# An attention layer with mixture of experts: the output projection as three fp32r products of high and low parts

## The chip, the cores and the metric

The kernel runs on one core of a Trainium2 chip. The metric is the device time of one execution in microseconds, the median of several runs. Engines: PE (TensorE), DVE (VectorE), ACT (ScalarE), POOL (GpSimd), and SP, which issues transfers.

## The reference

A gated cross-attention block and a top-2 mixture of 8 experts, for 8 batches of 256 tokens of width 256 and 120 keys per batch, 16 heads of 16. Cut to what matters:

```python
u = einsum('hbqd,hbkd->hbqk', q, k) * scale / sqrt(16)
attn = softmax(where(mask, -inf, tanh(u) * exp(log_C)))
out = moveaxis(einsum('hbqk,hbkd->hbqd', attn, v), 0, -2).reshape(query.shape)
x = x + tanh(g_xattn) * (out @ W_out.T)          # the projection
xn = layernorm(x)
top_w, top_idx = top_k(xn @ W_gate, 2)
for e in range(8):
    y_e = gelu(xn @ W_in[e] + b_in[e]) @ W_out[e] + b_out[e]
x = x + tanh(g_ffn) * sum_e combine[e] * y_e
```

The queries are layernorm(x), keys and values are the context. All is fp32.

## The kernel before, in words

The program has two halves. The first is a software pipeline over the batches, b = 0 to 7, written as step(b) for b = 0 to 9 on each engine; the second loops over the experts and, in each, over tiles of 256 token slots (19 in all), whose rows the first half has sent to a DRAM table by indirect DMA. Each engine runs its own instruction stream in the order of its code; semaphores tie them.

In step(b) PE turns the queries of batch b+1 (L865), makes the rest of the scores of batch b (L890), spreads the inverse sums of batch b-1 over the heads' rows (spread, L928, into RB), makes the gate logits of batch b-2 (gate, L960), a last group of scores, the projection of batch b-1 (project, L938), the first half of the values of batch b (L908 sums, L917 values), the rank of batch b-2 (L971, L972), the first scores of batch b+1, the transpose of the normalised rows of batch b-1 (turn_xn2, L865) and the second half of the values (in step 7 ahead of turn_xn2).

DVE in step(b): reciprocal of the softmax sums of b-1 (L575), high and low part of the keys of b+1 (L560, L562), low part of the queries (L568), attend (L581: att_t, the head outputs transposed, times RB), the choice of the top 2 experts for batch b-2 (L607 to L625), the normalised x of batch b+2 (L551), a piece of the first expert's weight split in steps 3 to 7 (L663, L666, L670 twice, L675), the residual of b-1 (L587, which reads the projection from PSUM), its statistics (L535, L539), the slots of b-2 (L632 to L654), the normalised rows of b-1 (norm2, L597, which waits for POOL's rstd, L324), and the statistics of b+3. ACT makes tanh (L444), exp (L454), copies of PSUM (L429, L437, L468) and the exp of the gap between the two gate logits (L462).

The projection multiplies att_t by W_out transposed, wo_sb, both fp32, into the bank AT, which the gate logits of the batches share. So project waits for attend and for the top-2 indices of the batch before, which are read out of AT:

```python
pe.wait_ge(att_done, b + 1)
if b >= 1:
    pe.wait_ge(topi_done, b)
```

keep_values on ACT (L437) writes att_t from AV, once the projection of the batch before has read it (proj_done). The products of scores and experts are made in fp32r already, as three products of a high and a low part: high times high, high times low, low times high. An fp32 product of 256 columns stands in the trace as two records, an fp32r one as one. The functions that the diff touches follow.

Of the kernel before, what the change touches and what calls it, by code (L numbers as in the profile page):

```python
# [6 lines left out]
def flamingo_layer(nc, x, keys_dram, vals_dram, mask_cols, scalars, wo_t, w_gate, w_in, b_in,  # L7
                   w_out, b_out, out):
    f32 = mybir.dt.float32
    f32r = mybir.dt.float32r  # L10
# [4 lines left out]
    ALU = mybir.AluOpType  # L15
# [3 lines left out]
    P = 128  # L19
    B, S, D = x.shape  # L20
# [3 lines left out]
    DC = D // P  # L24
# [35 lines left out]
    with ExitStack() as stack:  # L60
        first_half = stack.enter_context(ExitStack())

        def sb(name, shape, dt=f32, until=stack):
            return until.enter_context(nc.sbuf_tensor(name, shape, dt))

        def sem(name):
            return stack.enter_context(nc.semaphore(name))
# [50 lines left out]
        start = sb("start", [P, E])  # L118
# [25 lines left out]
        q_t = pair_of(lambda i: sb(f"q_t{i}", [P, 2, DC, S], f32r, until=first_half))  # L144
        inv_sum = sb("inv_sum", [P, P], until=first_half)
        att_t = sb("att_t", [P, DC, S], until=first_half)
        xn2_t = sb("xn2_t", [P, DC, S], until=first_half)
        wo_sb = sb("wo_sb", [P, DC, D], until=first_half)
        first_half.close()
        w_in_sb.append(sb("w_in_sb1", [P, 2, DC, F], f32r))  # L150
        w_out_sb.append(sb("w_out_sb1", [P, 2, FC, D], f32r))
# [11 lines left out]
        AT = bank[:, 5, :]  # L163
# [15 lines left out]
        def sems(*names):  # L179
            return [sem(n) for n in names]  # L180

        x_in = [sem(f"x_in{c}") for c in range(len(LOADS))]
        scal_in, mask_in, wo_in, wg_in, bias_in = sems("scal_in", "mask_in", "wo_in", "wg_in", "bias_in")
# [8 lines left out]
        sc_done, tanh_done, exp_done, sums_done, av_done, inv_done, rb_done, att_done = sems(  # L192
            "sc_done", "tanh_done", "exp_done", "sums_done", "av_done", "inv_done", "rb_done", "att_done")
        sel_done, pay_done, av_kept = sems("sel_done", "pay_done", "av_kept")
        proj_done, x2_done, bn2_done, mv2_done, ve2_done, rstd2_done, xn2_done = sems(
            "proj_done", "x2_done", "bn2_done", "mv2_done", "ve2_done", "rstd2_done", "xn2_done")
        t2_done, xn2_t_done, gate_done, topv_done, topi_done, gap_done, egap_done = sems(
# [215 lines left out]
        def _(act):  # L413
# [18 lines left out]
            def keep_values(b):  # L432

                act.wait_ge(av_done, 2 * b + 2)
                if b >= 1:
                    act.wait_ge(proj_done, b)
                act.activation(att_t[:, :, :], AV.rearrange("p (c q) -> p c q", c=DC), ACT.Copy).then_inc(av_kept, 1)  # L437

            def bounded(b, g):
# [49 lines left out]
                if 0 <= b - 1 < B:  # L489
                    xn2_turned(b - 1)  # L490

            act.dma_start(wo_sb[:, :, :], wo_t.rearrange("(c p) f -> p c f", p=P)).then_inc(wo_in, 16)
            act.dma_start(wg_sb[:, :, :], w_gate.rearrange("(c p) e -> p c e", p=P)).then_inc(wg_in, 16)
            queries(0)
            step(0)
# [33 lines left out]
        def _(dve):  # L529
# [12 lines left out]
            def stats1(b):  # L542
                stats(b, bn1, mv1, bn1_done, mv1_done)

            def norm1(b):

                dve.wait_ge(rstd1_done, b + 1)
                if b >= 1:
                    dve.wait_ge(tq_done, b)
                for s in range(ST):  # L550
                    ins = dve.tensor_scalar(xn[:, s, :], rows(b, s), mv1[:, s, 0:1], rstd1[:, s:s + 1],  # L551
                                            ALU.subtract, ALU.mult)
                ins.then_inc(xn_done, 1)

            def split_keys(b):

                if b >= 2:
                    dve.wait_ge(sc_done, (b - 1) * NG)
                dve.wait_ge(keys_in[b], 16)
                dve.tensor_copy(keys[b % 2][:, 0, :, :], keys_raw[:, b, :, :]).then_inc(khi_done, 1)  # L560
                dve.wait_ge(khi_done, b + 1)
                dve.tensor_tensor(keys[b % 2][:, 1, :, :], keys_raw[:, b, :, :], keys[b % 2][:, 0, :, :], ALU.subtract  # L562
                                  ).then_inc(klo_done, 1)

            def low_query(b):

                dve.wait_ge(q_high, b + 1)
                dve.tensor_tensor(q_t[b % 2][:, 1, :, :], TQ.rearrange("p (c q) -> p c q", c=DC), q_t[b % 2][:, 0, :, :],  # L568
                                  ALU.subtract).then_inc(q_low, 1)

            def invert(b):
                dve.wait_ge(sums_done, b + 1)
                if b >= 1:
                    dve.wait_ge(rb_done, b)
                dve.reciprocal(inv_sum[:, :], SV).then_inc(inv_done, 1)  # L575

            def attend(b):

                dve.wait_ge(av_kept, b + 1)
                dve.wait_ge(rb_done, b + 1)  # L580
                dve.tensor_tensor(att_t[:, :, :], att_t[:, :, :], RB.rearrange("p (c q) -> p c q", c=DC), ALU.mult  # L581
                                  ).then_inc(att_done, 1)

            def residual(b):
                dve.wait_ge(proj_done, b + 1)
                both = x_all[:, b * ST:(b + 1) * ST, :]
                dve.scalar_tensor_tensor(both, AT.rearrange("p (s d) -> p s d", s=ST), scal2[:, 2:3], both,  # L587
                                         ALU.mult, ALU.add).then_inc(x2_done, 1)
                dve.wait_ge(x2_done, b + 1)
                stats(b, bn2, mv2, bn2_done, mv2_done)  # L590
# [10 lines left out]
            def choose(b):  # L601

                dve.wait_ge(gate_done, b + 1)
                after = b + 1
                gt = gate_bank(b)
                for s in range(ST):
                    ins = dve.max(top_v[:, s, :], gt[:, s, :])  # L607
                ins.then_inc(topv_done, 1)
                dve.wait_ge(topv_done, after)
                for s in range(ST):  # L610
                    ins = dve.max_index(top_i[:, s, :], top_v[:, s, :], gt[:, s, :])
                ins.then_inc(topi_done, 1)
                if b >= 1:
                    dve.wait_ge(egap_done, b)
                dve.tensor_tensor(gap[:, :], top_v[:, :, 1], top_v[:, :, 0], ALU.subtract).then_inc(gap_done, 1)
                dve.wait_ge(topi_done, after)
                if b >= 1:
                    dve.wait_ge(pay_done, b)
                dve.tensor_copy(idx[:, :, :].rearrange("p k s -> p s k"), top_i[:, :, 0:TOPK]).then_inc(idx_done, 1)
                dve.wait_ge(idx_done, after)  # L620
                dve.tensor_tensor(onehot[:, :, :, :].rearrange("p k s e -> p (k s) e"),
                                  idx[:, :, :].rearrange("p k s -> p (k s)").unsqueeze(2).to_broadcast([P, TOPK * ST, E]),
                                  e_iota[:, :, :], ALU.is_equal).then_inc(onehot_done, 1)
                dve.wait_ge(onehot_done, after)
                dve.tensor_tensor(member[:, :, :], onehot[:, 0, :, :], onehot[:, 1, :, :], ALU.add  # L625
                                  ).then_inc(member_done, 1)
# [101 lines left out]
            def step(b):  # L728
                if 0 <= b - 1 < B:
                    invert(b - 1)  # L730
                if b + 1 < B:
                    split_keys(b + 1)
                    low_query(b + 1)
                if 0 <= b - 1 < B:
                    attend(b - 1)
                if 0 <= b - 2:
                    choose(b - 2)
                if b + 2 < B:
                    norm1(b + 2)
                first_weights(b)  # L740
                if 0 <= b - 1 < B:
                    residual(b - 1)
                if 0 <= b - 2:
                    slots(b - 2)
                if 0 <= b - 1 < B:
                    norm2(b - 1)
                if b + 3 < B:
                    stats1(b + 3)

            step(0)  # L750
            dve.wait_ge(scal_done, 2)
            dve.wait_ge(x_in[3], 16)
            step(1)
# [106 lines left out]
        def _(pe):  # L860
# [69 lines left out]
                ins.then_inc(rb_done, 1)  # L930

            def project(b):
                pe.wait_ge(att_done, b + 1)
                if b >= 1:
                    pe.wait_ge(topi_done, b)
                for s in range(ST):
                    for c in range(DC):
                        ins = pe.matmul(AT[:, s * D:(s + 1) * D], att_t[:, c, s * P:(s + 1) * P], wo_sb[:, c, :],  # L938
                                        start=(c == 0), stop=(c == DC - 1))
                ins.then_inc(proj_done, 1)  # L940

            def turn_xn2(b):
# [67 lines left out]
            scores(0, 0)  # L1010
            scores(0, 1)
            step(0)
            pe.wait_ge(wo_in, 16)
            step(1)
            pe.wait_ge(wg_in, 16)
            pe.wait_ge(consts_done, 1)
# [100 lines left out]
```

## Time and profile before

| | us |
|---|---|
| median of 3 runs | 382.64 (380.7 to 382.72) |
| the profiled execution | 380.24 |
| its span, first to last instruction | 378.5 |
| PE busy | 338.8 (90% of the span) |
| DVE busy | 271.0 (72%) |
| ACT busy | 195.4 (52%) |
| POOL busy | 130.8 (35%) |
| first half, to the last gate | about 121 |

The span is divided into the first half, in which all four engines work on three batches at once, a passage in which the last rows go to DRAM and come back, and the expert half from about 136 us, in which PE runs almost without a break. Busy shares are averages over these; what a change in the first half is worth must be read there, from the chain of waits (which engine's work ended last at each point) and from the idle time ahead of each instruction.

### The profile page before, as it was taken

Reading aid. Unit: us, or ns where it says so; the run is one execution under the profiler, and the core shown is the slowest. Engines: PE = TensorE matmul, PEld = TensorE weight load, DVE = VectorE, ACT = ScalarE, POOL = GpSimd, SP = SyncE. Lnnn points to the kernel's source line nnn. Section 1 sums busy time; section 2 is a strip of 40 time slices with the busy share of each in tenths; the row PEclk is TensorE's granted clock in tenths of the full one; section 3 lists DMA queues with packets and bytes.
Section 4 is the critical chain, followed back from the end, with each engine's and each line's share of the span. In section 5 each row is a group of like instructions: output and inputs, shape, how many; then the busy total and the mean of one; then the engine's idle time right before and its main releaser. Section 6 shows DMA issues by size and latency. Waiting matters only on the chain.

```text
span 378.5 us, 9720 instructions
## 1 busy us (share of the span) xinstructions
PE 338.8 (90%) x3384; PEld 315.0 (83%) x3385; DVE 271.0 (72%) x713; ACT 195.4 (52%) x391; POOL 130.8 (35%) x169
## 2 busy tenths in 40 slices
PE   7799999999983189999999999999999999999990
PEld 7676777677763179999999999999999999999990
DVE  3746787878574228879887879879798888885560
ACT  2787787669731115653356434653366524663340
POOL 2512346543556500443133322433134421333213
PEclk9799999999997569999999999999999999999996
DMA  6998254218112227333829538375228522332122
GB/s 180 302 280 255 83 195 169 72 44 299 66 65 84 106 71 237 56 53 101 239 28 240 114 77 240 52 207 140 43 28 244 110 44 31 73 56 47 38 26 28
DMA packets 35028, 45.63 MB, mean 121 GB/s; under 512 B 3135, under 2 KB 30783, under 8 KB 34879
## 3 DMA queue, kind: packets, MB, share of 16 engines
q1 hardware_dynamic: 24184, 30.30, 27.5%
q0 software_dynamic: 7088, 9.51, 14.1%
q10 hardware_dynamic: 3735, 5.55, 4.8%
q8 instruction: 13, 0.21, 0.2%
q14 instruction: 8, 0.07, 0.1%
HBM read 29.49 MB, written 15.86 MB: 120 GB/s over the span
## 4 chain that ended last, share of the span: by engine, by line
PE 77%; DVE 11%; issue 4%; DMA 3%; POOL 2%; ACT 1%; SPq 0%; POOLq 0%; DVEq 0%
PE bank L1035 29%; PE bank L1048 19%; PE bank L1054 9%; PE bank L865 5%; PE bank L890 3%; PE bank L908 3%; PE bank L917 3%; PE bank L928 2%; PE bank L938 2%; PE bank L960 2%; DVE bn L535 2%; DVE pay L597 1%; DMA x_all<-x 1%; DVE x_all L587 1%; POOL rstd L324 1%
## 5 line engine op out<-in xcount | busy, mean ns | idle before, releaser
L519 ACT ACTIVATE hid_parts<-bank,b_in_now 128x256 fp32r<-128x256 f32 x152 | 66.5, 510 | 124.8 <-PE bank L1035 124.8
L399 POOL DMA_INDIRECT out<-y_sb,dest_i x38 | 69.9, 1840 | 172.5 <-DVE y_sb L843 166.7
L1035 PE MATMUL bank<-xs_t,w_in_sb 128*128 128x256 f32 x912 | 112.2, 282 | 3.3 <-issue 3.0
L1035 PEld LDWEIGHTS bank<-xs_t,w_in_sb 128*128 128x128 f32 x912 | 109.4, 189 | 4.9 <-issue 4.4
L1048 PE MATMUL bank<-w_out_sb,hid_parts 128*128 128x256 f32 x608 | 76.7, 284 | 0.0
L1048 PEld LDWEIGHTS bank<-w_out_sb,hid_parts 128*128 128x128 f32 x608 | 73.3, 189 | 0.0
L519 ACT ACTIVATE hid<-bank,b_in_now 128x256 f32<-128x256 f32 x152 | 67.1, 523 | 0.0
L814 DVE TENSOR_TENSOR hid_parts<-hid,hid_parts 128x512 fp32r<-128x512 f32 x76 | 51.9, 685 | 10.9 <-ACT hid L519 10.7
L1054 PE MATMUL bank<-w_out_sb,hid_parts 128*128 128x256 f32 x304 | 39.0, 281 | 0.0
L1054 PEld LDWEIGHTS bank<-w_out_sb,hid_parts 128*128 128x128 f32 x304 | 37.4, 188 | 0.0
L444 ACT ACTIVATE probs<-bank,scal 120x1024 f32<-120x1024 f32 x32 | 34.6, 1123 | 3.6 <-PE bank L890 2.8
L339 POOL DMA_INDIRECT slot_rows<-pay,slot_i x32 | 32.4, 1014 | 10.2 <-issue 7.0
L454 ACT ACTIVATE probs<-probs,key_bias,scal 120x2048 f32<-120x2048 f32 x16 | 33.7, 2104 | 0.3
L783 DVE CAST xs_t<-bank 128x512 fp32r<-128x512 f32 x20 | 13.8, 691 | 26.1 <-PE bank L865 26.1
L890 PE MATMUL bank<-q_t,keys 32*120 32x256 f32 x384 | 26.7, 300 | 2.0 <-DVE q_t L568 2.0
L890 PEld LDWEIGHTS bank<-q_t,keys 32*120 32x120 f32 x384 | 21.8, 184 | 5.4 <-issue 4.2
L322 POOL TENSOR_SCALAR ve<-mv 128x2 f32<-128x2 f32 x16 | 3.7, 231 | 56.4 <-DVE mv L539 56.3
L693 DVE TENSOR_TENSOR w_in_sb<-w_in_raw,w_in_sb x17 | 20.8, 1225 | 2.6 <-DVE w_in_sb L688 1.7
L703 DVE TENSOR_TENSOR w_out_sb<-w_out_raw,w_out_sb x17 | 20.7, 1217 | 0.0
L1005 PE MATMUL bank<-ident 128*128 128x128 f32 x56 | 11.4, 390 | 10.1 <-DMA slot_rows<-pay,slot_i 8.4
L1005 PEld LDWEIGHTS bank<-ident 128*128 128x128 f32 x56 | 10.9, 299 | 9.8 <-issue 8.5
L843 DVE SCALAR_TENSOR_TENSOR y_sb<-bank,wgt,b_wgt 128x256 f32<-128x256 f32 x38 | 16.8, 479 | 3.1 <-PE bank L1054 2.2
(119 smaller groups left out, 377.9 us busy)
## 6 DMA issues: line engine op xcount, KB each, us to landing
w_in_raw<-w_in SPq DMA_DIRECT2D x6, 1024.0 KB, 5.8
w_out_raw<-w_out SPq DMA_DIRECT2D x6, 1024.0 KB, 9.6
xs<-slot_rows SPq DMA_DIRECT2D x20, 260.0 KB
slot_rows<-pad SPq DMA_DIRECT2D x16, 260.0 KB, 9.0
out<-x_all SPq DMA_DIRECT2D x8, 256.0 KB, 2.4
w_in_raw<-w_in ACTq DMA_DIRECT2D x2, 1024.0 KB, 6.6
w_out_raw<-w_out ACTq DMA_DIRECT2D x2, 1024.0 KB, 8.3
keys_raw<-keys_dram SPq DMA_DIRECT2D x8, 240.0 KB, 10.7
```

Of the source, the lines that this page charges most:

```text
L339: pool.indirect_dma_start(out=slots_dram, out_offset=bass.IndirectOffsetOnAxis(ap=slot_i[b % 2][:, k, s:s + 1], axis=0), in_=pay[b % 2][:, ...
L399: pool.indirect_dma_start(out=out, out_offset=bass.IndirectOffsetOnAxis(ap=dest_i[:, s:s + 1], axis=0), in_=y_sb[:, s, :], in_offset=None, ...
L444: act.activation(probs[:, b % 2, g * GH:(g + 1) * GH, :], SC[0:NK, 2 * (g % 2):2 * (g % 2) + 2, :].rearrange("k r (h q) -> k (r h) q", q=S ...
L454: act.activation(both, both, ACT.Exp, bias=key_bias[:, b:b + 1], scale=scal2[0:NK, 1:2]).then_inc(exp_done, 1)
L519: ins = act.activation(out[:, m + k, :], HB[m // 2][:, k * SLOT:(k + 1) * SLOT], ACT.Gelu, bias=b_in_now[i][:, m + k:m + k + 1])
L693: dve.tensor_tensor(low, raw, high, ALU.subtract)
L814: dve.tensor_tensor(hid_parts[:, 1, 2 * m:2 * m + 2, :], hid[:, 2 * m:2 * m + 2, :], hid_parts[:, 0, 2 * m:2 * m + 2, :], ALU.subtract).th ...
L890: ins = pe.matmul(SC[0:NK, 2 * (g % 2) + r, p * S:(p + 1) * S], k[rows, k_part, c * PH + p, :], q[rows, q_part, c, :], start=((k_part, q_p ...
L1005: pe.matmul(AT[:, 0:P], ident[:, :], ident[:, :], start=True, stop=True)
L1035: ins = pe.matmul(HB[m // 2][:, (m % 2) * SLOT:(m % 2 + 1) * SLOT], w_in_sb[i][:, w_part, c, m * P:(m + 1) * P], xs_t[:, x_part, c, :], st ...
L1048: pe.matmul(YB[s][:, 0:D], hid_parts[:, 0, m, s * P:(s + 1) * P], w_out_sb[i][:, w_part, m, :], start=(m == 0 and w_part == 0), stop=False)
L1054: ins = pe.matmul(YB[s][:, 0:D], hid_parts[:, 1, m, s * P:(s + 1) * P], w_out_sb[i][:, 0, m, :], start=False, stop=(m == FC - 1))
```

## The change

Between attend and the choice DVE now makes two fp32r tensors of att_t: its high part (a cast) and its low part (the difference). PE takes them in 12 products of 256 columns in the place of 4 fp32 ones: for each half of the tokens, high times high and high times low of the weights, then low times high. It waits for the high part first, and for the low part ahead of the first product that reads it. The weights wo are split once, by DVE behind step 0; their load goes to the tile xn2_t, which is not in use yet. ACT's keep_values waits for the low part (att_low) where it waited for proj_done. att_parts takes 8 KB per partition more in the first half, wo_sb twice its size.

```diff
         att_t = sb("att_t", [P, DC, S], until=first_half)
+        att_parts = sb("att_parts", [P, 2, DC, S], f32r, until=first_half)
         xn2_t = sb("xn2_t", [P, DC, S], until=first_half)
-        wo_sb = sb("wo_sb", [P, DC, D], until=first_half)
+        wo_sb = sb("wo_sb", [P, 2, DC, D], f32r, until=first_half)
+        wo_raw = xn2_t
...
                 if b >= 1:
-                    act.wait_ge(proj_done, b)
+                    act.wait_ge(att_low, b)
                 act.activation(att_t[:, :, :], AV.rearrange("p (c q) -> p c q", c=DC), ACT.Copy).then_inc(av_kept, 1)
...
-            act.dma_start(wo_sb[:, :, :], wo_t.rearrange("(c p) f -> p c f", p=P)).then_inc(wo_in, 16)
+            act.dma_start(wo_raw[:, :, :], wo_t.rearrange("(c p) f -> p c f", p=P)).then_inc(wo_in, 16)
...
                 dve.tensor_tensor(att_t[:, :, :], att_t[:, :, :], RB.rearrange("p (c q) -> p c q", c=DC), ALU.mult
                                   ).then_inc(att_done, 1)
+                dve.wait_ge(att_done, b + 1)
+                if b >= 1:
+                    dve.wait_ge(proj_done, b)
+                dve.tensor_copy(att_parts[:, 0, :, :], att_t[:, :, :]).then_inc(att_high, 1)
+                dve.wait_ge(att_high, b + 1)
+                dve.tensor_tensor(att_parts[:, 1, :, :], att_t[:, :, :], att_parts[:, 0, :, :], ALU.subtract
+                                  ).then_inc(att_low, 1)
+
+            def split_wo():
+                dve.wait_ge(wo_in, 16)
+                dve.tensor_copy(wo_sb[:, 0, :, :], wo_raw[:, :, :]).then_inc(wo_high, 1)
+                dve.wait_ge(wo_high, 1)
+                dve.tensor_tensor(wo_sb[:, 1, :, :], wo_raw[:, :, :], wo_sb[:, 0, :, :], ALU.subtract
+                                  ).then_inc(wo_low, 1)
...
             step(0)
+            split_wo()
             dve.wait_ge(scal_done, 2)
...
             def project(b):
-                pe.wait_ge(att_done, b + 1)
+                pe.wait_ge(att_high, b + 1)
                 if b >= 1:
                     pe.wait_ge(topi_done, b)
                 for s in range(ST):
-                    for c in range(DC):
-                        ins = pe.matmul(AT[:, s * D:(s + 1) * D], att_t[:, c, s * P:(s + 1) * P], wo_sb[:, c, :],
-                                        start=(c == 0), stop=(c == DC - 1))
+                    for a_part, w_parts in ((0, (0, 1)), (1, (0,))):
+                        if s == 0 and a_part == 1:
+                            pe.wait_ge(att_low, b + 1)
+                        for c in range(DC):
+                            for w_part in w_parts:
+                                ins = pe.matmul(AT[:, s * D:(s + 1) * D], att_parts[:, a_part, c, s * P:(s + 1) * P],
+                                                wo_sb[:, w_part, c, :], start=(a_part == 0 and c == 0 and w_part == 0),
+                                                stop=(a_part == 1 and c == DC - 1))
                 ins.then_inc(proj_done, 1)
...
-            pe.wait_ge(wo_in, 16)
+            pe.wait_ge(wo_low, 1)
             step(1)
```

DVE in step 3, from attend to the residual, before:

```order
L581 TENSOR_TENSOR att_t<-att_t,bank 128x512
L607 MAX top_v<-bank 128x8 x2
L611 MAX_INDEX top_i<-top_v,bank 128x8 x2
L615 TENSOR_TENSOR gap<-top_v 128x2
L619 CAST idx<-top_i 128x2x2
L621 TENSOR_TENSOR onehot<-idx,e_iota 128x32
L625 TENSOR_TENSOR member<-onehot 128x16
L551 TENSOR_SCALAR xn<-x_all,mv,rstd 128x256 x2
L663 CAST w_in_sb<-w_in_raw 128x2048
L587 SCALAR_TENSOR_TENSOR x_all<-bank,scal,x_all 128x512
```

and with the change (its line numbers are those of the changed file):

```order
L584 TENSOR_TENSOR att_t<-att_t,bank 128x512
L589 CAST att_parts<-att_t 128x512
L591 TENSOR_TENSOR att_parts<-att_t,att_parts 128x512
L624 MAX top_v<-bank 128x8 x2
L628 MAX_INDEX top_i<-top_v,bank 128x8 x2
L632 TENSOR_TENSOR gap<-top_v 128x2
L636 CAST idx<-top_i 128x2x2
L638 TENSOR_TENSOR onehot<-idx,e_iota 128x32
L642 TENSOR_TENSOR member<-onehot 128x16
L554 TENSOR_SCALAR xn<-x_all,mv,rstd 128x256 x2
L680 CAST w_in_sb<-w_in_raw 128x2048
L604 SCALAR_TENSOR_TENSOR x_all<-bank,scal,x_all 128x512
```

Two instructions, L589 and L591, stand between attend (L581, now L584) and the first MAX of the choice (L607, now L624), and so ahead of all the rest of the step.

PE in step 3, from the spread of the inverse sums to the values, before:

```order
L928 MATMUL bank<-inv_sum,sel 128x128 x4
L960 MATMUL bank<-wg_sb,xn_t 128x8 x4
L890 MATMUL bank<-q_t,keys 120x256 x12
L938 MATMUL bank<-wo_sb,att_t 128x256 x4
L908 MATMUL bank<-probs,ones_pad 32x128 x16
L917 MATMUL bank<-probs,vals 32x256 x8
```

and with the change:

```order
L946 MATMUL bank<-inv_sum,sel 128x128 x4
L983 MATMUL bank<-wg_sb,xn_t 128x8 x4
L908 MATMUL bank<-q_t,keys 120x256 x12
L960 MATMUL bank<-wo_sb,att_parts 128x256 x12
L926 MATMUL bank<-probs,ones_pad 32x128 x16
L935 MATMUL bank<-probs,vals 32x256 x8
```

Nothing moves on PE: the projection keeps its place behind the last scores, with 12 products where 4 stood.

## Rows read from the trace of the kernel before

**Rows 1.** The chain of waits, steps 3 to 5 and 7: start us, us, what ran.
```profile
50.35 0.81 PE bank L960 x8
...
53.13 1.14 DVE w_in_sb L663
54.27 0.67 DVE x_all L587
...
57.29 0.81 DVE pay L597 x2
58.14 0.66 PE bank L865 x4
...
63.24 0.81 PE bank L960 x8
...
78.77 1.13 DVE w_in_sb L670
...
102.86 2.27 DVE w_out_sb L675 x2
```

**Rows 2.** Waits between 35 and 114 us: us in total, times, longest us.
```profile
PE bank L865 <- DVE pay L597: 4.3, 6, 0.9
```

**Rows 3.** Timeline of step 3: start us, us, engine, line, form, [idle before].
```profile
50.46 0.69 DVE L581 TENSOR_TENSOR att_t<-att_t,bank 128x512 f32<-128x512 f32 x1 [0.70 <-PE bank L928]
...
51.18 0.24 DVE L607 MAX8 top_v<-bank 128x8 f32<-128x8 f32 x2
51.37 0.73 POOL L324 TENSOR_TENSOR rstd<-ve,minus_half 128x2 f32<-128x2 f32 x1
...
51.68 0.17 DVE L611 FIND_INDEX8 top_i<-top_v,bank 128x8 uint32<-128x8 f32 x1
51.76 0.14 DVE L615 TENSOR_TENSOR gap<-top_v 128x2 f32<-128x2 f32 x1
...
51.99 1.98 PE L938 MATMUL bank<-wo_sb,att_t 128*128 128x256 f32 x8
```

**Rows 4.** Lines L560 and L562 alone: duration ns min/median/max, starts, forms.
```profile
L560 DVE CAST keys<-keys_raw x8: 345/348/478, 8.3 to 86.2; 128x480 fp32r<-128x480 f32 x8
...
L562 DVE TENSOR_TENSOR keys<-keys_raw,keys x8: 657/659/668, 8.7 to 86.6; 128x480 fp32r<-128x480 f32 x8
```

**Rows 5.** The chain of waits: one projection, and one run of L1048.
```profile
39.46 1.93 PE bank L938 x8
...
145.70 3.80 PE bank L1048 x32
```

**Rows 6.** Timeline of step 1.
```profile
26.11 0.69 DVE L581 TENSOR_TENSOR att_t<-att_t,bank 128x512 f32<-128x512 f32 x1 [0.73 <-PE bank L928]
...
28.89 0.75 DVE L587 SCALAR_TENSOR_TENSOR x_all<-bank,scal,x_all 128x512 f32<-128x512 f32 x1 [1.44 <-PE bank L938]
```

**Rows 7.** Timelines of step 2 (two rows), 6 and 8.
```profile
39.09 0.17 DVE L611 FIND_INDEX8 top_i<-top_v,bank 128x8 uint32<-128x8 f32 x1
...
41.42 0.75 DVE L587 SCALAR_TENSOR_TENSOR x_all<-bank,scal,x_all 128x512 f32<-128x512 f32 x1 [0.88 <-PE bank L938]
...
92.38 0.75 DVE L587 SCALAR_TENSOR_TENSOR x_all<-bank,scal,x_all 128x512 f32<-128x512 f32 x1 [0.38 <-PE bank L938]
...
112.55 1.97 PE L938 MATMUL bank<-wo_sb,att_t 128*128 128x256 f32 x8 [0.85 <-DVE top_i L611]
```

**Rows 8.** The load of wo_sb, and DVE's next start after step 0.
```profile
L492 ACTq DMA_DIRECT2D wo_sb<-wo_t x1: 437/437/437, 5.7 to 5.7; - x1
...
DMA to landing us min/median/max: 8.4/8.4/8.4
...
22.73 0.96 DVE L575 RECIPROCAL inv_sum<-bank 128x128 f32<-128x128 f32 x1 [5.45 <-PE bank L908]
```

**Rows 9.** Windows: us, then busy us of PE and the others, PEclk, DMA, GB/s.
```profile
46.00:84.00 38.00, 35.56 (x533) 28.14 (x526) 31.01 (x109) 29.22 (x30) 20.46 (x37) 1.00 0.36 120
...
116.00:120.00 4.00, 0.92 (x6) 0.68 (x6) 2.03 (x13) 0.60 (x1) 2.93 (x7) 0.90 0.19 66
```

More of the change, by code:

```diff
@@ L194, in flamingo_layer @@
         sel_done, pay_done, av_kept = sems("sel_done", "pay_done", "av_kept")
+        wo_high, wo_low, att_high, att_low = sems("wo_high", "wo_low", "att_high", "att_low")
         proj_done, x2_done, bn2_done, mv2_done, ve2_done, rstd2_done, xn2_done = sems(
```

## The prediction

> **What bounds the kernel now.** I read the chain of waits first. In step 3 of the attention half it goes from the gate products on PE (L960, ending at 51.16) to DVE, through the first weight's split (L663), the residual (L587) and, by the statistics and POOL's rstd, to the normalised rows (L597), and back to PE's transpose of them, L865 at 58.14; the next gate ends at 64.05. Steps 5 and 7 have L670 and L675 in the place of L663 [rows 1], and step 4 has L666 there. So the reader should see a loop in which DVE, not PE, sets a step's length from the gate to the transpose. The list of waits says the same: PE waited for L597 in 6 steps between 35 and 114 us, 4.3 us in all, 0.9 at the longest [rows 2]. PE is busy 35.56 of 38 us from 46 to 84 [rows 9], which looks like the bound, but what idle time it has stands just ahead of that transpose.
>
> Then I read the timeline of step 3. DVE multiplies att_t (L581, 50.46 to 51.15), and L607 follows at 51.18; the last L611 ends at 51.85, and the projection L938 starts at 51.99 [rows 3]. DVE runs from L581 to L587 with no gap: whatever is put behind L581 moves all that follows.
>
> **What the change adds on DVE, per batch.** A cast of 128x512 to fp32r and a subtraction with both inputs in SBUF, both directly behind L581 and ahead of the top-2 choice. The nearest rows are the split of the keys, of the same kind with 480 columns: 348 ns and 659 ns [rows 4]. Scaled by 512/480 these would be 371 and 703 ns at most, since part of each is fixed; L581 itself, one full pass over 512 columns, takes 0.69 [rows 3]. I take 0.36 and 0.69. Each of the two waits for the one before it, which costs about 0.03 (as from 51.15 to 51.18), and a follower without such a wait starts some 0.08 before the end of the one ahead, as L615 (51.76) does on L611 (ending 51.85) [rows 3]. So with L581 at 50.46: cast 51.18 to 51.54, subtraction 51.57 to 52.26, L607 at 52.18 instead of 51.18. **The choice comes 1.0 us later in each step.** Bounds: 0.95 with the pair at the 480-column durations, 1.1 with the cast at its longest, 478 ns [rows 4]; I keep 1.0, as the median lies by the shortest.
>
> **What it saves on PE.** A projection is 4 fp32 products in 1.93 us on the chain, and becomes 12 fp32r products of a 128x128 stationary and 256 columns, which is the form of L1048: 32 of those take 3.80, so 0.119 each [rows 5]. 12 x 0.119 = 1.42, a saving of 0.51 per batch. Bounds: nothing saved (1.93), and 1.42.
>
> **Where either counts.**
> - Step 1: no choice stands behind L581 yet. L581 ends at 26.80; the cast is done at 27.19, the subtraction at 27.91. The first four products run in between, the other eight (0.95) start at about 28.0, so L587 starts at 28.97 against 28.89 [rows 6]: +0.1.
> - Steps 3, 4, 5 and 7: DVE is back to back from the choice to L587, with a weight's split in it [rows 1]. The projection starts a microsecond later too, when top_i is there (52.85, and 0.14 to PE as before), and ends at 54.4, before DVE comes to L587 at 55.2. So nothing of PE's saving counts: +1.0 each, **+4.0**. PE idles 0.9 more ahead of the projection, and about 0.6 more ahead of the transpose.
> - Steps 2, 6 and 8: here L587 waits for the projection, 0.88 us in step 2 and 0.38 in step 6 [rows 7]. But the projection itself needs top_i: in step 8 PE waits for it by name, 0.85; in step 2 the last L611 ends at 39.26 [rows 7], just before the projection that the chain has from 39.46 on [rows 5]. So its start moves by 1.0 and its end by 1.0 - 0.51: +0.5 each, **+1.5**. In step 6 DVE's own queue gives the same, 1.0 less the 0.38 and the 0.08 of overlap.
> - Once: the split of wo. Its load is issued at 5.7 and lands 8.4 later, at 14.1; DVE idles 5.45 us before 22.73 [rows 8], so 1.1 us from 17.3 on is hidden, and costs only if the load lands after 21.6.
> - ACT: the copy of AV waits for att_low, which comes before proj_done: nothing. The exp of the gap (L462) comes 1.0 later, and the last tanh and exp of the step queue behind it; PE reads these in the values behind the transpose, which is 1.0 later itself, or in step 7 just ahead of it, where PE waits for L597 anyway: nothing.
> - The expert half is not touched: nothing.
>
> The sum is 0.1 + 4.0 + 1.5 = 5.6. The profiled execution took 380.24 (span 378.5), so it becomes 385.8; the median of the runs shown, 382.64, lies 2.4 above the profiled one, and for it I forecast **388.2**.
>
> **The rivals.**
> - **PE is the bound after all: faster.** Then only the saving counts: 8 x 0.51 = 4.1, so 378.5. For it: PE is busy 94% of a stretch [rows 9]. Against: PE waits for L597 in every step [rows 2]. It decides if cast and subtraction fit before the gate's products are read; DVE has the 0.03 between L581 and L607 there, and they need 1.0. 3%.
> - **No difference.** If in steps 3, 4, 5 and 7 something other than DVE ended last (POOL's rstd, or the slots behind rank on PE), these steps would hide the added pair, and only step 1 and the half terms stay, 1.6: 384.2. Against: DVE's unbroken run to L587. 8%.
> - **POOL holds DVE.** The pair runs beside POOL's L324, 51.37 to 52.10 [rows 3]. If POOL held the subtraction from 51.57 to 52.10, that is 0.5 more in each of steps 3, 4 and 5, 1.5 in all: 389.7. Against: L615 reads both inputs in SBUF at 51.76, beside L324, and takes 0.14 [rows 3]. For: the cast's longest, 478 against 348 ns [rows 4], so something can stretch it. 8%.
> The Trainium skill, "SBUF — State Buffer", section "Who interferes with whom", states this as a rule: a DVE op with two SBUF inputs and a GpSimd op that reads SBUF exclude each other for the whole instruction, and so does a cast in a two-port mode. By that rule the sum is this rival's; L615's row does not agree with it.
> - **The clock falls.** PE gets longer idle spells (0.9 and about 1.5 in a step). From 46 to 84 us the granted clock was 1.00, which is 2.4 GHz; from 116 to 120, with PE busy 0.92 of 4 us, it began to fall, 0.90 [rows 9]. At 1.2 GHz in one step, the PE part of the loop from the transpose at 58.14 to the gate's end at 64.05 [rows 1], 5.9 us, would double: 394.1. 6%.
> The Trainium skill, "TensorE: Matmul & The Clock Gate", section "HAM oscillation — how this bites in real kernels", says that waits between bursts of products throttle PE again; no row shows whether waits as short as these do.
> - **The products are no faster.** At fp32's 0.48 a product (1.93 / 4), 12 take 5.8; from 53.0 the projection would end at 58.8, 3.6 after DVE wants it, in eight steps 29: 417. Against: L1048, same shape and type, at 0.119 [rows 5]. 1%.
>
> **How the numbers follow.** The forecast has what is left, 74%. Its own bounds: below, 0.95 in four steps, no half terms, 3.9: 386.5; above, no saving on PE in the three steps where it counts (+1.5) and the longest cast in all eight (+1.0): 390.7. To leave out no more than 2 in 10, and because the runs before lie from 380.7 to 382.72 around the median, the range takes in the no-difference case below, and above the held DVE with the longest cast and half of PE's saving lost: **384.2 to 391.5**. About 0.5%, 1.9 us, is what a measurement of this kernel can tell from no change. Faster 0.03; same 0.08, the second rival; slower 0.89, all others.
>
> **What would show it.** Right: a cast near 0.36 and a subtraction near 0.69; the choice 1.7 after the start of the attend instead of 0.7; PE idle ahead of the projection by top_i, about 0.9 in the steps with a weight's split; 12 products in 1.4; steps 3, 4, 5 and 7 longer by 1.0 from transpose to transpose, 2 and 6 by 0.5; an expert half of the same length. Wrong: DVE idle between the subtraction and the choice, a granted clock below 1.00 before 110 us, the cast near 0.7 (a plain pass, +2.7 in all), or a step in which rstd ends last.

## The result and the profile after

| | before | changed |
|---|---|---|
| median of 4 runs | 382.68 us (380.7 to 383.21) | 390.19 us (387.62 to 391.42) |
| ratio of the two | | 1.0187, 95% interval 1.0146 to 1.0228 |
| the profiled execution, its span | 380.24, 378.5 | 391.42, 389.7 |

The changed kernel is 1.9% slower, 7.1 us by the ratio; the forecast was 5.6 more, 388.2, with a range to 391.5. Its profiled execution is the slowest of the four, 11.2 us over the one shown of before, so it holds more than the typical loss. The ratios of the experiments below leave out six executions that were more than 1.5% longer than the fastest of the same kernel, 1140.61 us in the pair alone, 1126.98 in the products alone, 395.52 and 396.55 in the filled waits, 394.2 and 386.36 in the changed kernel and the kernel before with late weights, while the medians count them.

The page of the changed kernel, the engines' busy times and the granted clock in 40 slices:

```profile
PE 339.8 (87%) x3416; PEld 317.6 (82%) x3417; DVE 279.4 (72%) x731; ACT 196.0 (50%) x391; POOL 126.8 (33%) x169
...
PEclk9589899999998557999999999999999999999996
```

DVE has 8.4 us more work than the 271.0 before; the share of PE fell by three points. The clock (PEclk, tenths of full speed in each slice) has a dip in the fifth slice (about 39 to 49 us) that the profile before had not: 0.79 and 0.78 of full speed from 40 to 48 us. Its second and third slices are lower too, 5 and 8 where before has 7 and 9; there the first attend starts 0.80 later (26.91 against 26.11), while in the second profile of the changed kernel, with 9 and 9, it starts at 25.52.

The chain of waits in step 3 (start us, us, what ran), to be read beside [rows 1]:

```profile
54.80 0.70 DVE att_t L584
55.53 0.44 DVE att_parts L589
55.99 0.69 DVE att_parts L591
57.81 0.73 DVE xn L554 x2
58.54 1.14 DVE w_in_sb L680
59.68 0.67 DVE x_all L604
...
62.71 0.74 DVE pay L614 x2
63.50 0.66 PE bank L883 x4
```

The chain now runs over DVE from attend on, through the cast and the subtraction, where before it came in from PE's gate only at the choice. The timeline of the same step, beside [rows 3]:

```profile
54.80 0.69 DVE L584 TENSOR_TENSOR att_t<-att_t,bank 128x512 f32<-128x512 f32 x1 [0.69 <-PE bank L946]
...
55.21 0.78 POOL L327 TENSOR_TENSOR rstd<-ve,minus_half 128x2 f32<-128x2 f32 x1
...
55.53 0.43 DVE L589 CAST att_parts<-att_t 128x512 fp32r<-128x512 f32 x1
...
55.99 0.69 DVE L591 TENSOR_TENSOR att_parts<-att_t,att_parts 128x512 fp32r<-128x512 f32 x1
56.59 0.24 DVE L624 MAX8 top_v<-bank 128x8 f32<-128x8 f32 x2
...
57.40 1.66 PE L960 MATMUL bank<-wo_sb,att_parts 128*128 128x256 f32 x12 [1.02 <-DVE top_i L628]
...
58.99 1.08 PE L926 MATMUL bank<-probs,ones_pad 120*32 120x128 f32 x32
```

The first MAX comes 1.79 after attend's start instead of 0.72, so 1.07 late; PE stands idle for 1.02 ahead of the projection; and the values begin 1.59 after the projection's start, against 1.91 before (51.99 in [rows 3] to 53.90 in that trace). The list of waits between 35 and 125 us:

```profile
PE bank L960 <- DVE top_i L628: 8.0, 7, 1.9
...
PE bank L883 <- DVE pay L614: 5.5, 6, 1.2
```

PE now waits 8.0 us for top_i, which it did once before, and 5.5 instead of 4.3 for the normalised rows [rows 2]. The new lines by themselves (duration ns min/median/max):

```profile
L589 DVE CAST att_parts<-att_t x8: 426/426/428, 27.6 to 121.1; 128x512 fp32r<-128x512 f32 x8
...
L591 DVE TENSOR_TENSOR att_parts<-att_t,att_parts x8: 692/693/693, 28.1 to 121.5; 128x512 fp32r<-128x512 f32 x8
```

Both are at least as even as the lines of [rows 4], but the cast is at 426, not 360.

Where the time went, by starts of the residual (L587 before, L604 now): the first starts 1.20 later, and from step 1 to 2 it is 15.59 us against 12.53, with the dip of the clock in it. Then, from step 2 to 3, 13.91 us against 12.76; 3 to 4, 13.91 against 12.89; 4 to 5, 13.81 against 12.75; 5 to 6, 13.32 against 12.56; 6 to 7, 13.75 against 12.67; 7 to 8, 10.45 against 9.51. That is 6.0 in six steps, with the clock at 1.00 in both. From the last gate to the first expert product it is 17.30 us in both traces; from there to the end 240.05 against 239.58.

### The profile page after: what moved, and what is told of

Its sections match the earlier page's. It is cut to its first block, busy times and chain, and to the rows that moved or that the text cites. A ratio compares the mean times of both kernels' runs of the same rounds, so it can differ in the third digit from the quotient of the medians.

```text
span 389.7 us, 9809 instructions
## 1 busy us (share of the span) xinstructions
PE 339.8 (87%) x3416; PEld 317.6 (82%) x3417; DVE 279.4 (72%) x731; ACT 196.0 (50%) x391; POOL 126.8 (33%) x169
## 3 DMA queue, kind: packets, MB, share of 16 engines
q0 software_dynamic: 7088, 9.51, 13.6%
## 4 chain that ended last, share of the span: by engine, by line
PE 72%; DVE 14%; issue 5%; DMA 2%; POOL 2%; ACT 2%; ACTq 0%; SPq 0%; DVEq 0%; POOLq 0%
PE bank L1058 28%; PE bank L1071 18%; PE bank L1077 9%; PE bank L883 4%; PE bank L926 3%; PE bank L935 2%; PE bank L908 2%; PE bank L960 2%; PE bank L946 2%; DVE bn L538 2%; DVE att_t L584 1%; POOL rstd L327 1%; DVE pay L614 1%; DVE att_parts L591 1%; DMA x_all<-x 1%
## 5 line engine op out<-in xcount | busy, mean ns | idle before, releaser
L402 POOL DMA_INDIRECT out<-y_sb,dest_i x38 | 65.3, 1718 | 177.6 <-DVE y_sb L861 171.8
L801 DVE CAST xs_t<-bank 128x512 fp32r<-128x512 f32 x20 | 13.8, 692 | 25.9 <-PE bank L883 25.9
L960 PE MATMUL bank<-wo_sb,att_parts 128*128 128x256 f32 x96 | 15.0, 309 | 8.4 <-DVE top_i L628 8.0
L960 PEld LDWEIGHTS bank<-wo_sb,att_parts 128*128 128x128 f32 x96 | 13.2, 208 | 9.9 <-issue 9.1
L1028 PE MATMUL bank<-ident 128*128 128x128 f32 x56 | 10.6, 368 | 10.1 <-DMA slot_rows<-pay,slot_i 8.4
```

The costliest lines, as they stand in the source:

```text
L402: pool.indirect_dma_start(out=out, out_offset=bass.IndirectOffsetOnAxis(ap=dest_i[:, s:s + 1], axis=0), in_=y_sb[:, s, :], in_offset=None, ...
L960: ins = pe.matmul(AT[:, s * D:(s + 1) * D], att_parts[:, a_part, c, s * P:(s + 1) * P], wo_sb[:, w_part, c, :], start=(a_part == 0 and c = ...
```

## The experiments

Each was timed in five rounds beside the kernel before on the same chip; before had medians of 381.67 to 382.57 us there. The theories that the expectations name: D, DVE's queue sets the step; P, the products cost; T, the late top_i is what costs; C, PE's longer waits lower its clock; and S and L, which the expectations themselves state.

**The change again.**

> The changed kernel once more, with a second profile. Theory D (DVE's queue: cast and subtraction behind attend, 1.15 us in each of steps 3, 4, 5 and 7, some 0.9 in steps 2, 6 and 8): about 7 us slower than before, and in the profile steps 3, 4 and 5 again longer by 1.0 to 1.15 from transpose to transpose; if the low clock of step 2 and the long DMA issue there belong to single executions, they are absent or weaker here. Theory C (the change lowers PE's clock and stalls ACT's issue in step 2): both stand here again and most of what lies above 5.6 us is in steps 0 to 2.

Median 391.1 against 381.94, ratio 1.0193 (1.0145 to 1.024). Steps 3 to 8 of its profile repeat: 14.0, 13.81, 13.33, 13.74, 10.26 from residual to residual for the last five. The clock's dip in step 2 is there again, and a second one in step 3, with 2.90 us for the 12 products where 1.66 is normal:

```profile
55.74 2.90 PE L960 MATMUL bank<-wo_sb,att_parts 128*128 128x256 f32 x12 [1.00 <-DVE top_i L628]
```

In step 3 of the first profile there was no dip, behind a wait of the same length. This step then lasts 15.76 from residual to residual, 1.85 more than in the first profile. So D holds for the steady part, and the dips come in some executions and not in others.

**The pair on DVE alone.** Cast and subtraction go into the kernel before, and nobody reads what they write:

```diff
                                   ).then_inc(att_done, 1)
+                dve.wait_ge(att_done, b + 1)
+                dve.tensor_copy(att_parts[:, 0, :, :], att_t[:, :, :]).then_inc(att_high, 1)
+                dve.wait_ge(att_high, b + 1)
+                dve.tensor_tensor(att_parts[:, 1, :, :], att_t[:, :, :], att_parts[:, 0, :, :], ALU.subtract
+                                  ).then_inc(att_low, 1)
```

> DVE makes the high and low part of att_t as the change does, but nobody reads them: PE keeps its 4 fp32 products, wo is not split. Theory D: the pair costs its full 1.15 in steps 2 to 8, 7 x 1.1 = 7.7 us over before, a little more than the changed kernel, which saves some 0.35 on PE in three steps. Theory P (the fp32r products and their waits are what costs): near before, under +3 us.

391.35, ratio 1.0221 (1.0178 to 1.0264), 8.4 us: as D has it, and 1.3 more than the changed kernel by the ratios, though the two intervals overlap. Its profiled execution, the fastest of its six, had the clock at 1.00 from the start to 120 us, and shows the loss undisturbed: from residual to residual 13.58, 13.82, 13.88, 13.88, 13.62, 13.74 and 11.29, where before has 12.53, 12.76, 12.89, 12.75, 12.56, 12.67 and 9.51 (in the last the granted clock fell to 0.53 here). Its step 3:

```profile
50.71 0.69 DVE L584 TENSOR_TENSOR att_t<-att_t,bank 128x512 f32<-128x512 f32 x1 [0.70 <-PE bank L936]
...
51.61 0.83 POOL L326 TENSOR_TENSOR rstd<-ve,minus_half 128x2 f32<-128x2 f32 x1
...
51.89 0.69 DVE L589 TENSOR_TENSOR att_parts<-att_t,att_parts 128x512 fp32r<-128x512 f32 x1
...
53.30 1.97 PE L946 MATMUL bank<-wo_sb,att_t 128*128 128x256 f32 x8 [1.00 <-DVE top_i L619]
...
55.49 0.74 DVE L595 SCALAR_TENSOR_TENSOR x_all<-bank,scal,x_all 128x512 f32<-128x512 f32 x1
```

The old fp32 projection waits just as long for top_i, and DVE still doesn't wait for it: the products are not what costs. P falls.

**The products alone.** attend writes the high part itself, the low part of att_t is left out, and the third product takes the low weights again:

```diff
-                dve.tensor_tensor(att_t[:, :, :], att_t[:, :, :], RB...
+                dve.tensor_tensor(att_parts[:, 0, :, :], att_t[:, :, :], RB...
...
+                                ins = pe.matmul(AT[:, s * D:(s + 1) * D], att_parts[:, 0, c, s * P:(s + 1) * P],
+                                                wo_sb[:, max(w_part, a_part), c, :], ...
```

> PE makes 12 fp32r products as in the change, on a high part that attend writes directly; the low part of att_t is left out (the third product takes the low weights again), so DVE has no pair; wo is split once. Theory D: faster than before by what PE saves where the projection is waited for, steps 1, 2, 6 and 8, 4 x 0.35 = 1.4 us, and no more. Theory P: slower than before by 3 us or more. If wo's split were not hidden, +1 on either.

381.43, ratio 0.9971 (0.9939 to 1.0003): 1.1 us faster, on the edge of what can be told, where 1.4 was expected. W_out's split is in this kernel too, so it is not quite the products alone. PE saves what it saves only where it is waited for. In step 3, the projection and what follows it:

```profile
53.19 1.68 PE L953 MATMUL bank<-wo_sb,att_parts 128*128 128x256 f32 x12
...
54.79 1.08 PE L921 MATMUL bank<-probs,ones_pad 120*32 120x128 f32 x32
```

1.60 us from start to start, again, so 0.31 saved, not 0.51. From attend to the residual, steps 1, 2, 6 and 8 are each 0.29 to 0.31 shorter than before, 1.2 in all, and steps 3, 4, 5 and 7 are within 0.02 of it. This profile has a dip of the clock too, 0.60 from 72 to 76 us, behind a wait of 1.07 for the normalised rows, though there is no pair in it. The two halves of the change, +8.4 and -1.1, add up to 7.3; together they measured 7.1 and 7.4.

**The pair twice.** A second cast and subtraction into a tile that nobody reads, ahead of the first.

> The changed kernel with cast and subtraction made twice, the first time into a tile that nobody reads. Theory D: each of 7 steps gets 1.15 longer again, 8 us over the changed kernel, in steps 1 and 8 too since PE's projection waits for the pair there. If DVE's queue were not the bound of a step, 3 us or less.

409.62, ratio 1.0683 (1.0635 to 1.0731): by the medians 27.7 us over before, 18.5 over the changed kernel, and not 8. A step got 3.3 longer, not 1.15. The windows (us, PE, PEld, DVE, ACT, POOL busy, PEclk, DMA share, GB/s) and the timeline around one projection say why:

```profile
62.00:66.00 4.00, 2.08 (x10) 2.11 (x11) 3.86 (x16) 2.41 (x4) 0.00 (x0) 0.64 0.03 7
66.00:70.00 4.00, 4.00 (x52) 2.70 (x51) 2.00 (x7) 1.21 (x1) 0.93 (x2) 0.51 0.20 68
```

```profile
63.92 2.90 PE L965 MATMUL bank<-wo_sb,att_parts 128*128 128x256 f32 x12 [2.08 <-DVE top_i L633]
...
66.75 1.94 PE L931 MATMUL bank<-probs,ones_pad 120*32 120x128 f32 x32
```

PE idles 2.08, the clock goes to half (1.2 GHz), and the projection and the sums (1.94 instead of 1.08) run at it. My expectation had the pair's time and missed this; it is the clock rival of the prediction.

**The waits filled.** Idle products ahead of each projection's wait, 7 in the kernel with the pair twice, 3 in the changed one:

```diff
+                if b >= 1:
+                    pe.wait_ge(av_kept, b + 1)
+                    for _ in range(7):
+                        pe.matmul(AV[:, 0:P], ident[:, :], ident[:, :], start=True, stop=True)
                 pe.wait_ge(att_high, b + 1)
```

> The kernel with cast and subtraction made twice (27.7 us over before, the clock at 0.5 for some 6 us behind each 2.1 us wait for top_i), with 7 idle products (1.9 us) ahead of each projection's wait. Theory C: the falls go, and with them about 2 us in each of 6 or 7 steps, some 12 us under the kernel without the filling, which leaves about 8 us over the changed kernel, DVE's second pair. If the half clock came of anything else than the idle time: no faster.

398.87 (ratio 1.0426, 1.0382 to 1.047) against 409.62: 10.8 us back by the medians, 9.8 by the ratios, for work that computes nothing. The same stretch of time:

```profile
62.00:66.00 4.00, 3.69 (x63) 2.89 (x62) 3.90 (x13) 3.31 (x3) 0.00 (x0) 1.00 0.01 5
66.00:70.00 4.00, 2.81 (x64) 2.43 (x65) 2.97 (x17) 0.80 (x2) 2.94 (x7) 1.00 0.21 70
```

The steps from 3 on last 14.8 instead of 17.0 in the mean, at 1.00 from 52 us on. What is left over the changed kernel, 7.8 us by the medians and 8.9 by the ratios, is the second pair's size, as D has it. So with a 2.1 us wait in every step the clock is the greater part, some 10 of 18.5.

> The changed kernel with 3 idle products of 128 columns in fp32 (about 0.8 us) into AV ahead of each projection's wait, where PE now idles 1.0 us. Theory C (PE's wait ahead of the projection is followed by half the clock in one or two steps of an execution, 1.3 to 2 us each): the falls in steps 2 and 3 are gone and the median is 1 to 3 us under the changed kernel's. If the falls come from elsewhere: no difference, and falls remain.

391.95, ratio 1.0263 (1.0206 to 1.032), no faster than the changed kernel, where 1 to 3 us were expected if the dips cost them. Its profile has the clock at 1.00 from 20 to 120 us, so the dips of steps 2 and 3 are absent there; its executions still reach from 389.49 to 396.55. With the pair alone, whose profile has no dip and the full loss, this says that the dips aren't most of the loss at a wait of 1.0 us. What they add to the median stays unmeasured, since only the profiled execution of each kernel shows them.

**The choice ahead of the pair.** DVE's order in a step becomes attend, choice, cast, subtraction.

> The changed kernel with the order of DVE's work in a step altered: attend, choice of the experts, then cast and subtraction. If it is the sum of DVE's queue up to the residual that counts (D), nothing is won: within 1 us of the changed kernel, PE waiting as long ahead of the projection, for the parts instead of top_i. If the late top_i is what costs (T): back to within 2 us of before.

390.67, ratio 1.0223 (1.0179 to 1.0267), the same as the change within the intervals, so T falls. PE waits for the parts instead of top_i, 0.84 in step 3, and the steps 3 to 5 last 13.9, 13.9 and 13.8 from residual to residual, as in the changed kernel. It is the length of DVE's queue from attend to the residual that counts, not what stands first in it.

**The first weights' split out of the loop.** Its pieces move behind the statistics at the end of DVE's step, the last one behind the plan:

```diff
-                first_weights(b)
                 if 0 <= b - 1 < B:
                     residual(b - 1)
...
                     stats1(b + 3)
+                if b != 7:
+                    first_weights(b)
```

> The kernel before, with the pieces of the first weights' split moved behind the statistics at the end of DVE's step (the last one behind the plan). Theory D: DVE then waits for the fp32 projection in each step, at 53.97 in step 3 instead of 54.18: -0.2 in steps 3, 4 and 5 and -0.65 in step 7, 1.2 us faster than before in all. If the weights' pieces were not in the loop: no difference.

> The changed kernel with the pieces of the first weights' split moved out of the loop in the same way. Theory D: the choice stays 1.1 us late and the projection with it, but the residual then waits for the projection only, which ends some 0.7 later than before instead of the residual 1.1: about 0.4 won in steps 3, 4 and 5 and 0.9 in step 7, 2 us under the changed kernel, 5 over before.

383.12, ratio 1.0035 (0.9998 to 1.0071), and 390.61, ratio 1.0202 (1.0153 to 1.0251): neither won. The steps did what D has: in the kernel before, 12.6, 12.66, 12.58 and, from 6 to 7, 12.01 instead of 12.67; in the changed one 13.46, 13.41, 13.32 in steps 3 to 5 instead of 13.9, 13.9, 13.8, so some 0.5 less in each. Step 6 of the changed one took 14.57 instead of 13.32, with a dip of the clock (0.57 from 96 to 100 us), and step 7 12.83 instead of 13.75. The kernel before won 1.2 in its steps, as expected, and gave it back at the end: from the last gate to the first expert product it took 18.91 us, and 18.70 in the changed one, not 17.30. POOL's sends beside DVE's last piece, in the kernel before with late weights:

```profile
123.36 1.06 POOL L339 DMA_INDIRECT slot_rows<-pay,slot_i  x1 [0.84 <-DVE slot_i L654]
...
124.10 2.34 DVE L675 TENSOR_TENSOR w_out_sb<-w_out_raw,w_out_sb 128x1024 fp32r<-128x1024 f32 x2
...
124.72 2.58 POOL L339 DMA_INDIRECT slot_rows<-pay,slot_i  x1 [0.30 <-DVE plan L778]
...
127.60 0.96 POOL L339 DMA_INDIRECT slot_rows<-pay,slot_i  x1 [0.30 <-issue]
```

The second send takes 2.58 instead of 0.96 and ends 0.86 after DVE's two subtractions, each with both inputs in SBUF. Earlier in the same trace a send that started at 95.28, beside the last 0.80 us of another piece (L670), took 1.76 instead of 1.09.

**The high part on ACT.** ACT casts att_t behind its first exp, DVE subtracts behind the choice, PE takes all high products first, and the weights' pieces are late:

```diff
+            def high_att(b):
+                act.wait_ge(att_done, b + 1)
+                if b >= 1:
+                    act.wait_ge(proj_done, b)
+                act.activation(att_parts[:, 0, :, :], att_t[:, :, :], ACT.Copy).then_inc(att_high, 1)
```

> Parts made another way: ACT makes the high part (0.6 us) behind its first exp, DVE only the subtraction and behind the choice, the weights' pieces out of the loop, and PE takes all high products of both halves first, one start for the bank. Theory D: top_i is no longer late, the projection starts behind the scores at about 52.0, waits for the low part until about 53.2 and ends at 53.8, DVE reaches the residual at about 53.9 against 54.2 before: 0.3 won in each step and 0.9 in step 7, 2 to 3 us under before. If ACT's delay (0.6) reaches the loop: near before.

383.8, ratio 1.0054 (1.0027 to 1.0082): 5 us better than the change by the ratios, still 2.1 slower than before, where 2 to 3 faster was expected. In steps 3 to 7 it has 12.50, 12.57, 12.49, 12.89 and 11.93 from residual to residual, 1.3 under before in all; the passage (19.08 us) takes back 1.8 as above, and step 2 lasts 13.93 against 12.53. Its last piece was then put behind the last of POOL's sends (DVE waits for `sent`):

> The kernel with the high part made by ACT, its last weights' split put behind the last indirect DMA instead of beside it. Theory L (DVE's two-input subtraction of 2.27 us held one of POOL's indirect DMAs, 2.58 us instead of 0.96, at the end of the first half): from the last gate to the first expert product 17.3 us again instead of 19.1, and the median 1.6 to 1.8 lower, at before's or 0.5 under it. If the longer DMA came of its place in the queue: as slow as with the split beside it.

383.52, ratio 1.0023 (0.999 to 1.0056). The passage is 17.04 us again, with all sends of that step at 0.96 to 1.06:

```profile
127.44 1.06 POOL L342 DMA_INDIRECT slot_rows<-pay,slot_i  x1 [0.84 <-DVE slot_i L680]
...
128.80 0.97 POOL L342 DMA_INDIRECT slot_rows<-pay,slot_i  x1 [0.30 <-DVE plan L807]
```

So L holds for the passage. The median fell by less than expected. In its profiled execution the first expert tile ran its 48 products in 8.66 us on the chain, where the version before it has 6.39 for the same run; the granted clock was 0.52 and 0.63 from 140 to 148 us, against 0.69 and 1.00 there. Whether the moved piece brings this or one execution wasn't tried. No version was shown to beat the kernel before.

**The split of W_out alone.** As in the change, behind step 0, into parts that nobody reads; PE waits for it.

> The kernel before, with W_out split by DVE behind step 0 into parts that nobody reads; all else as before. My step (hidden in DVE's 5.45 us of idle time): no difference. Theory S (the split is what makes ACT's issue of w_in_raw in step 2 long, 1.2 to 1.8 us in eight of the profiles with it, 0.46 to 0.51 in the three without): the issue is long here too and the kernel 1 us or more slower than before.

383.76, ratio 1.0033 (1.0001 to 1.0066): about 1.3 us, barely clear of nothing, though DVE is idle around it. What differs in the traces is ACT's issue of the w_in_raw load ahead of step 2; in the kernel before it took 0.46, here and in the changed kernel:

```profile
34.66 1.38 ACTq L500 DMA_DIRECT2D w_in_raw<-w_in  x1
```

```profile
34.95 1.77 ACTq L501 DMA_DIRECT2D w_in_raw<-w_in  x1
```

ACT's next function stands behind it, and the chain of waits of the changed kernel runs through it to the attend of step 2:

```profile
34.95 1.77 ACTq L501
37.03 0.80 issue
37.83 1.11 ACT probs L447
38.94 0.50 ACT q_t L432
39.46 0.65 DVE q_t L571
40.15 0.70 DVE att_t L584
```

In the profiles it took 1.16 to 1.79 us in nine of the ten kernels with the split, and 0.46 to 0.51 in the three without; the one exception is the kernel with the choice first, 0.46. From the residual of step 1 to the attend of step 2 it is 8.98 us in the four profiles with a short issue, this exception among them, and 9.53 to 10.11 in all the others (9.67 here, 10.06 in the changed kernel). So what the long issue costs there is shown, 0.6 to 1.1 us; that the split brings it on is likely, with one exception against it, and by what path a split at 17 us would reach an issue at 34 stays open.

## Why the prediction was right, and where its sizes were off

- **DVE bounds the loop, and the pair lies in it.** Shown: the pair alone costs 8.4 us, and exchanging choice and pair changes nothing that can be told. Of the forecast's own signs of being wrong one did appear, a granted clock below 1.00 before 110 us (0.78 in step 2 of the profile); it is dealt with below.
- **The choice comes 1.0 later.** It was 1.07: the cast takes 426 ns, not 360. The row it was scaled from has 348 for 480 columns [rows 4]; the step from there was not proportional, and the upper bound, 478, held it. The cast of wo, also 128x512, took 392 ns, so 426 isn't the length of every such cast either.
- **Steps 3, 4, 5 and 7: +4.0.** They were 1.15, 1.02, 1.06 and 1.08, 4.3 in all.
- **Steps 2, 6 and 8: +0.5 each.** 6 and 8 were 0.76 and 0.94. The term of PE's saving was too large: 12 products at the pace of a long run, 1.42 [rows 5], where the projection takes 1.59 to 1.60 from its start to the values', 0.32 less than before and not 0.51. In step 8 it took 1.85, and 0.12 was saved. Step 2 has the dip of the clock and the long issue in this trace, 3.06 over before. With the waits filled the clock stayed at 1.00, and step 2 was 1.84 over: 1.09 from the residual to attend, where the long issue lies, and 0.75 from attend to the residual, as in step 6.
- **Step 1: +0.1.** This term was too small. From attend's start to the residual it is 3.18 us (26.91 to 30.09) against 2.78 [rows 6]: 0.4. PE waits 0.41 for the high part and the 12 products, with the low part's wait inside, take 1.94.
- **The split of W_out: nothing.** It lies where I put it, 17.19 to 18.30, in DVE's idle time, yet its experiment came out 1.3 us slower, on the edge of the interval. The hiding on DVE was right; what the forecast didn't look at is ACT's issue in step 2, which is longer in nine of the ten kernels with the split and costs 0.6 to 1.1 us on the chain.
- **The sum.** With the measured terms, 0.4 + 0.75 for step 2 without the issue + 4.3 + 0.76 + 0.94 = 7.2, against 7.1 by the ratio, whose interval is 5.6 to 8.7 us. The forecast's 5.6 lacked 0.3 in the full steps, 0.3 in step 1, and 1.0 in the three steps with PE's saving. With the long issue of step 2 the terms come to 8.2, also within the interval; that 7.2 meets 7.1 so closely is in part luck. The time lay in the range by room that was meant for other rivals too, but the forecast's own upper bound, 390.7, would have held it as well.
- **The rivals.** PE as the bound, no difference and slow products are excluded. POOL holding DVE: in the changed kernel's profile the subtraction L591 never lies beside L327, which ends just as it starts (55.99 in step 3). It does in step 3 of the pair alone, 0.55 us long, where L326 started first, and the subtraction took 0.69 as ever; so DVE was not held. POOL may have been: its rstd took 0.78 to 0.86 in steps 3 to 5 beside the cast or the subtraction, against 0.73 in [rows 3] and 0.72 to 0.73 with the choice first, with nobody waiting. The Trainium skill, "SBUF — State Buffer", section "Who interferes with whom", has a DVE instruction with two SBUF inputs and a GpSimd one that reads SBUF exclude each other, and lets the one that starts first go first; in the pair's case POOL started first and DVE did not wait, so the measurement doesn't agree. With the weights' last piece (2.58 against 0.96), DVE had started first, POOL's send was the one held, and the passage grew by 1.6 us. The same section of the Trainium skill tells that a tensor_tensor did not stall such a DMA; here one did, and the measurement decides.
- **The clock.** It falls in single steps of some executions of the changed kernel, worth 1.2 us in the projection alone (2.90 against 1.66), and it fell in the products alone as well, so the pair's wait is not its only cause. It became the greater part only with 2.1 us of idle time. The Trainium skill, "TensorE: Matmul & The Clock Gate", section "HAM oscillation — how this bites in real kernels", ties such dips to waits between bursts; the filled waits of the pair twice agree, with some 10 us back.

## What to carry to other kernels

A faster product is worth only what somebody waits for: here 0.3 us in four of eight steps, 1.2 us in all by the trace, while the two vector instructions that prepare it stood in the loop and cost 0.75 to 1.15 us in every step but the first. Before adding to an engine's queue, find in the trace the stretch in which it runs without a gap and follow who waits at its end; exchanging the order within that stretch helped nothing here. Work moved into an idle gap must be held against what other engines do beside it: the weights' split left DVE's loop and came back as a held DMA of POOL.

## What the hardware showed that I had not expected

- A DVE subtraction pair with both inputs in SBUF (2.34 us) stretched a DMA_INDIRECT of POOL beside it from 0.96 to 2.58 us; put behind the sends, they are 0.96 to 1.06 again. Not every overlap does it: in the changed kernel a send at 94.09 kept 0.97 beside a 0.66 us subtraction of that kind at 94.12.
- Cost is not linear in a wait's length: 1.0 us of PE idle time ahead of the projection cost about its own length, and dips came in some profiles and not in others; 2.1 us brought the granted clock to about 0.5 and cost 3.3 us a step, of which idle products worth 1.8 us of PE took back 2.2.
- A cast of 512 columns took 426 ns in each of eight batches, where the median of one of 480 was 348; another of 512, once, took 392.
- The issue of one DMA on ACT's queue, 0.46 us in one kernel, took up to 1.79 in others that differ from it elsewhere, and the next attend came up to 1.1 us later.
